# Four mixtures whose tokens are turned before they are divided by their spread

**Profile.** The page is one execution under the profiler, slowest core; times in us unless marked ns, Lnnn a source line. Parts: engine busy times, 40 slices in busy tenths (PEclk is TensorE's granted clock), DMA queues, the critical chain, the costliest instruction groups (busy, mean ns, idle before and its releaser), DMA issues.

```text
span 170.6 us, 3651 instructions; the slowest of 8 cores (170.1 to 170.6 us)
## 1 busy us (share of the span) xinstructions
PE 164.5 (96%) x1356; PEld 148.3 (87%) x1356; DVE 88.7 (52%) x344; ACT 71.2 (42%) x278; POOL 2.7 (2%) x12
## 2 busy tenths in 40 slices
PE   7999999999999999999999999999999999999993
PEld 5689799997679889889999999999788699999992
DVE  3167745569456867757465555557766720110010
ACT  3034149363234524127555647688111244434330
POOL 5000000000000000000000000000000000000000
PEclk9999999999999999999999999999999999999999
DMA  5999999999999999920799999998700000000000
GB/s 149 219 319 324 318 339 326 338 337 329 342 341 335 335 336 347 306 95 0 214 282 282 320 344 291 307 283 283 261 6 4 2 0 0 4 0 2 0 4 12
DMA packets 6286, 35.56 MB, mean 208 GB/s; under 512 B 694, under 2 KB 1276, under 8 KB 5244
## 3 DMA queue, kind: packets, MB, share of 16 engines
q1 hardware_dynamic: 6264, 35.32, 64.3%
q10 hardware_dynamic: 4, 0.00, 0.0%
HBM read 35.26 MB, written 0.05 MB: 207 GB/s over the span
## 4 chain that ended last, share of the span: by engine, by line
PE 82%; DVE 10%; DMA 3%; issue 2%; ACT 1%; SPq 0%; DVEq 0%
PE ps L620 23%; PE ps L658 23%; PE ps L662 14%; PE ps L383 3%; PE ps L378 3%; DMA shared<-patches_dram 3%; PE ps L578 2%; PE ps L451 2%; PE ps L474 2%; PE ps L494 2%; DVE st L936 2%; PE ps L425 1%; DVE xhat L930 1%; DVE h L1232 1%; PE ps L544 1%
## 5 line engine op out<-in xcount | busy, mean ns | idle before, releaser
L658 PEld LDWEIGHTS ps<-xm,ring 128*128 128x128 f32 x392 | 56.1, 191 | 2.2
L658 PE MATMUL ps<-xm,ring 128*128 128x68 f32 x392 | 55.8, 262 | 0.0
L620 PE MATMUL ps<-ring,actT 128*68 128x192 f32 x244 | 53.5, 327 | 0.0
L383 PE MATMUL ps<-filler 128*128 128x256 bf16 x207 | 28.9, 283 | 1.8 <-POOL filler L885 1.1
L620 PEld LDWEIGHTS ps<-ring,actT 128*68 128x68 f32 x244 | 28.0, 141 | 2.0 <-DVE actT L1209 0.2
L662 PE MATMUL ps<-xlow,ring 128*128 128x136 f32 x196 | 29.1, 287 | 0.0
L383 PEld LDWEIGHTS ps<-filler 128*128 128x128 bf16 x207 | 20.3, 102 | 6.7 <-DVE mv L937 2.2
L662 PEld LDWEIGHTS ps<-xlow,ring 128*128 128x128 f32 x196 | 25.1, 190 | 0.1
L813 ACT ACTIVATE gate<-ps,bias_of 128x68 f32<-128x68 f32 x65 | 15.9, 315 | 18.5 <-PE ps L658 18.4
L1232 DVE SCALAR_TENSOR_TENSOR h<-ps,cw,h 68x192 f32<-68x192 f32 x21 | 8.6, 411 | 24.6 <-PE ps L620 24.6
L840 ACT ACTIVATE actT<-ps,bias_of 128x68 f32<-128x68 f32 x48 | 10.8, 324 | 14.7 <-PE ps L658 14.6
(11 more groups left out here) (205 smaller groups left out, 162.3 us busy)
## 6 DMA issues: line engine op xcount, KB each, us to landing
ring<-W_dram SPq DMA_DIRECT2D x24, 864.0 KB, 24.5
ring<-W_dram SPq DMA_DIRECT2D x8, 1152.0 KB, 8.2
p_l<-p_l_dram SPq DMA_DIRECT2D x1, 955.0 KB, 9.2
p_l<-p_l_dram SPq DMA_DIRECT2D x1, 905.0 KB, 27.3
p_l<-p_l_dram SPq DMA_DIRECT2D x1, 595.0 KB, 6.7
ring<-W_dram SPq DMA_DIRECT2D x1, 576.0 KB, 19.4
shared<-patches_dram SPq DMA_DIRECT2D x1, 390.0 KB, 3.6
p_m<-p_m_dram SPq DMA_DIRECT2D x1, 368.0 KB, 7.8
```

The source lines that it names most:

```text
L383: pe.matmul(ps[:, bank, 0:256], filler[:, 0:128], filler[:, :], start=True, stop=True)
L620: last = pe.matmul(y_of(L, e), actT[:, U % ACT_BUFS, k * T:(k + 1) * T], wd[k], start=(b == 0), stop=(b == m["down"] - 1))
L658: last = pe.matmul(hid[:, i * T:(i + 1) * T], wu[i], xm[:, :], start=(at == 0), stop=(at == n_up - 1))
```

**Timings so far.**

| | before |
|---|---|
| median of 3 | 173.19 us |
| profiled execution, device time | 172.4 us |
| profiled execution, span of the slowest core | 170.6 us |
| TensorE matmul, busy | 164.5 us (96%), of it 28.9 us on the filler |
| VectorE, busy | 88.7 us (52%) |
| ScalarE, busy | 71.2 us (42%) |
| chain that ended last | TensorE 82%, VectorE 10%, DMA 3%, issue 2%, ScalarE 1% |
| idle time of TensorE's matmuls put down to the norms' mean and normalised tokens | 0.8 us |

**Task.**

```python
h = h + _L0_attn_ref(_layernorm(h, axis=-1), ...)
h = h + _L0_ffn_ref(_layernorm(h, axis=-1), ...)
...
h = h + _L3_ffn_ref(_layernorm(h, axis=-1), ...)
```

**Change tried.** In the mixtures alone, r is left out of what is turned. VectorE centres the first 128 columns itself, ScalarE the other 64 (written twice), and TensorE turns these centred tokens while VectorE computes r. The first unit of each mixture and the router (that of the fourth mixture excepted) are fed with the centred tokens `xc`, `xclow`. VectorE spreads r over a diagonal, one more matmul with a matrix of ones puts r of every token on all partitions, and ScalarE copies that to `rstd_row`. With it VectorE multiplies the tokens (`xm`, `xlow`) for the units from the second on, and the first unit's hidden values, from PSUM into `hid0`. The router's logits are multiplied by r in VectorE, or in the exponential. The fourth mixture's router now follows in the second unit. The filler before the turn in mixtures goes from 9 (11) to 2 matmuls.

```diff
@@ -91,7 +91,7 @@
 BUSY, BUSY_SOFT = 6, 12
 PARTS, BUSY_PARTS = (0, 3, 5), 2
 AFTER_TURN = (1, 2, 2, 2, 1, 3, 3, 2)
-BUSY_SUMS, BUSY_NORM = (5, 7, 18, 10, 18, 7, 9, 12), (9, 9, 9, 9, 9, 11, 9, 9)
+BUSY_SUMS, BUSY_NORM = (5, 7, 18, 10, 18, 7, 9, 12), (9, 2, 9, 2, 9, 2, 9, 2)
...
+RSTD_BANK, RSTD_AT, GATE_AT = 3, 3, 5
...
+        def first_hidden(L, half):
+
+            w = UNITS_OF[MOE[L]["u0"]]["h"] * T
+            return hid0[:, half * w:(half + 1) * w]
+
+        def hidden_of(L, u, half):
+
+            return hidden_psum(MOE[L]["u0"] + u, half) if u else first_hidden(L, half)
...
                 keep_busy(BUSY_NORM[n], G_BANK)
-                x = xrms if n == 5 else xhat
                 for part in range(2):
-                    pe.wait_ge(ln_ready, 2 * n + part + 1)
                     if n % 2:
-                        last = flip(ps[:, X_BANKS[part], 0:T], x[0:T, part * K0:(part + 1) * K0])
+                        if part:
+                            pe.wait_ge(centred_ready, n + 1)
+                        else:
+                            pe.wait_ge(wide_centred, n // 2 + 1)
+                        last = flip(ps[:, X_BANKS[part], 0:T], centred[0:T, part * K0:(part + 1) * K0])
                     else:
+                        pe.wait_ge(ln_ready, n + part + 1)
                         for bank in XT_BANKS[part][:2 if twice else 1]:
                             last = flip(ps[0:KC, bank, 0:T], xhat[0:T, part * KC:(part + 1) * KC])
...
                     gw = v3(f"gw{L}", 2)
-                    if L != 1:
-
-                        pe.matmul(ps[0:T, G_BANK, 0:E], ident[:, 0:T], V[f"gwb{L}"], start=True, stop=False)
-                    pe.matmul(ps[0:T, G_BANK, 0:E], xm[:, :], gw[:, 0, :], start=(L == 1), stop=False)
-                    pe.matmul(ps[0:T, G_BANK, 0:E], xlow[:, 0, :], gw[:, 1, :], start=False,
+                    pe.matmul(ps[0:T, G_BANK, 0:E], xc[:, :], gw[:, 0, :], start=True, stop=False)
+                    pe.matmul(ps[0:T, G_BANK, 0:E], xclow[:, 0, :], gw[:, 1, :], start=False,
                               stop=True).then_inc(gate_psum, 1)
...
+                    if u == 1:
+                        pe.wait_ge(xn_ready, L + 1)
+                        if L == 3:
+                            router_hidden()
+                    wide_x, low_x = (xm, xlow) if u else (xc, xclow)
...
-                        if u == j == 0:
+                        if u == 0 and at == RSTD_AT:
+                            pe.wait_ge(diag_ready, L + 1)
+                            pe.matmul(ps[:, RSTD_BANK, 0:T], ones[:, :], rstd_diag[:, :], start=True,
+                                      stop=True).then_inc(rstd_psum, 1)
+                        if u == 0 and at == GATE_AT:
                             pe.wait_ge(x1_ready, X1_TAKEN.index(n) + 1)
-                            if L == 3:
-                                router_hidden()
-                            else:
+                            if L < 3:
                                 gate_logits()
                         if j < 0:
-                            last = pe.matmul(hid[:, i * T:(i + 1) * T], wu[i], xm[:, :], start=(at == 0),
+                            last = pe.matmul(hid[:, i * T:(i + 1) * T], wu[i], wide_x[:, :], start=(at == 0),
...
-                    if L == 3 and u == 0:
+                    if L == 3 and u == 1:
...
             def centre(n):
 
                 sc_.wait_ge(mean_ready, n + 1)
-                last = act_(centred[0:T, 0:D], stream(n), ACT.Identity, bias=mv[0:T, 0:1], scale=-1.0)
                 if n % 2:
-                    last = act_(centred[0:T, D:256], stream(n)[:, K0:D], ACT.Identity, bias=mv[0:T, 0:1], scale=-1.0)
-                last.then_inc(centred_ready, 1)
+                    if STREAM_BANK[n] is not None:
+                        sc_.wait_ge(wide_centred, n // 2 + 1)
+                    act_(centred[0:T, K0:256].rearrange("p (a b) -> p a b", a=2),
+                         stream(n)[:, K0:D].unsqueeze(1).broadcast_to([T, 2, K1]), ACT.Identity,
+                         bias=mv[0:T, 0:1], scale=-1.0).then_inc(centred_ready, 1)
+                else:
+                    act_(centred[0:T, 0:D], stream(n), ACT.Identity, bias=mv[0:T, 0:1],
+                         scale=-1.0).then_inc(centred_ready, 1)
                 if n in SAVED_BY_ACT:
                     act_(h[0:T, :], stream(n), ACT.Copy).then_inc(h_saved, 1)
-                if n == 5:
-                    sc_.wait_ge(factors_of_rstd, n + 1)
-                    act_(rstd5[0:T, :], nt[0:T, 6:7], ACT.Copy, scale=nt[0:T, 12:13]).then_inc(rstd_ready, 1)
 
             def take_x(n):
                 if n % 2:
                     sc_.wait_ge(xT_psum, 2 * n + 1)
                     scale = V["nscale"][:, 0:1] if n == 5 else 1.0
-                    act_(xm[:, :], ps[:, X_BANKS[0], 0:T], ACT.Copy, scale=scale).then_inc(x_ready, 1)
+                    act_(xc[:, :], ps[:, X_BANKS[0], 0:T], ACT.Copy, scale=scale).then_inc(x_ready, 1)
+                    if n == 5:
+                        sc_.wait_ge(factors_of_rstd, n + 1)
+                        act_(rstd5[0:T, :], nt[0:T, 6:7], ACT.Copy, scale=nt[0:T, 12:13]).then_inc(rstd_ready, 1)
+                    sc_.wait_ge(rstd_psum, n // 2 + 1)
+                    act_(rstd_row[:, :], ps[:, RSTD_BANK, 0:T], ACT.Copy).then_inc(rstd_row_ready, 1)
...
+                def router_relu():
...
-                        act_(sc[0:T, 0:E], ps[0:T, G_BANK, 0:E], ACT.Exp, scale=-1.0).then_inc(gate_out, 1)
+                        act_(sc[0:T, 0:E], ps[0:T, G_BANK, 0:E], ACT.Exp, scale=rstd[0:T, :]).then_inc(gate_out, 1)
...
+                def hidden_there(u, half):
+
+                    if u:
+                        sc_.wait_ge(h_psum, u0 + u + 1)
+                    else:
+                        sc_.wait_ge(h_scaled, 2 * L + half + 1)
...
+                    if L == 3 and u == 0:
+                        router_relu()
+                        gate_exp()
...
+                if n % 2:
+                    ts(centred[0:T, 0:K0], x_in[:, 0:K0], mv[0:T, 0:1], -1.0, ALU.subtract,
+                       ALU.mult).then_inc(wide_centred, 1)
...
+                if n % 2 == 0:
+                    dve.wait_ge(centred_ready, n + 1)
+                    normalise(xhat, D)
+                    return
+                factors = nt[0:T, 5 + w:6 + w], nt[0:T, 11 + w:12 + w]
+                ts(rstd_diag[0:T, :], ident[0:T, 0:T], *factors, ALU.mult, ALU.mult).then_inc(diag_ready, 1)
+                if n < 7:
+                    stt(out=rstd[0:T, :], in0=factors[0], scalar=-1.0 if n == 3 else 1.0, in1=factors[1], op0=ALU.mult,
+                        op1=ALU.mult).then_inc(rstd_taken, 1)
+
+            def add_normalised(n):
+
                 dve.wait_ge(centred_ready, n + 1)
-                if w == 1:
-                    normalise(xhat, 0, 256 if n % 2 else D)
-                    return
-                normalise(xrms, 1, 256)
-
+                dve.wait_ge(wide_centred, n // 2 + 1)
                 dve.wait_ge(rstd_ready, 1)
-                stt(out=h[0:T, :], in0=centred[0:T, 0:D], scalar=rstd5[0:T, :], in1=x_in,
+                stt(out=h[0:T, :], in0=centred[0:T, 0:D], scalar=rstd5[0:T, :], in1=stream(n),
...
+            def scale_tokens(n):
+
+                dve.wait_ge(rstd_row_ready, n // 2 + 1)
+                dve.wait_ge(x_ready, x_taken(n, 0))
+                dve.wait_ge(x1_ready, X1_TAKEN.index(n) + 1)
+                tt(xm[:, :], xc[:, :], rstd_row[:, :], ALU.mult)
+                tt(xlow[:, :, :], xclow[:, :, :], rstd_row[:, :].unsqueeze(1).broadcast_to([128, 2, T]),
+                   ALU.mult).then_inc(xn_ready, 1)
...
                     dve.wait_ge(cw_ready, L + 1)
 
                 if L >= 2:
+                    if L == 3:
+                        scale_hidden()
                     dve.wait_ge(gate_psum, L + 1)
+                    if L == 2:
+                        dve.wait_ge(rstd_taken, L + 1)
+                        link(stt(out=lg[0:T, 0:E], in0=logits, scalar=rstd[0:T, :], in1=V["gwb2"][0:T, :], op0=ALU.mult,
+                                 op1=ALU.add))
+                        logits = lg[0:T, 0:E]
                     dve.tensor_copy(candidates, logits)
                     link(dve.max(top_values[:, 8 - top:16 - top], logits))
 
                     ts(nmx, top_values[:, 8 - top:9 - top], -1.0, None, ALU.mult).then_inc(gate_in, 1)
+                    if L == 2:
+                        scale_hidden()
                     link(dve.match_replace(field, top_values[:, 0:8], field, MARK))
                     dve.wait_ge(gate_out, L + 1)
...
-                    dve.tensor_reduce(nmx, logits, AX, ALU.max, negate=True).then_inc(gate_in, 1)
+                    dve.wait_ge(rstd_taken, L + 1)
+                    link(stt(out=lg[0:T, 0:E], in0=logits, scalar=rstd[0:T, :], in1=V["gwb0"][0:T, :], op0=ALU.mult,
+                             op1=ALU.add))
```

(89 more changed lines are left out.)

**Estimate beforehand.** It took VectorE's chain to bound each mixture's norm and TensorE's own work the inside of a mixture. Savings of 0.55 + 0.85 + 0.2 + 0.7 = 2.3 us, with an allowance for small waits, gave 171.1 us, range 169.8 to 172.7.

**After the run.** Faster: a run takes 1.4% less time than it did.

The changed kernel takes 170.51 us (median of 4, 170.29 to 170.97) against 173.16 us before. The ratio is 0.9862 with a 95% interval of 0.9833 to 0.9891: 2.4 us less, between 1.9 and 2.9. One of the four executions before, of 199.79 us, was in the chip's slower state: the median of 173.16 us takes it in, the ratio leaves it out. The forecast was 171.1 us, with a change within 2% as the likeliest outcome.

A forecast was written before the change was run, and what follows sets the result against it.

The forecast's parts named there:

- The chain at the norm: At a mixture's norm the end hangs on VectorE's chain; in the second mixture the turn starts 0.9 us earlier.
- The cost of the centring in VectorE: Centring 128 columns at a mixture's norm costs about what the old product's first half takes up to the turn, 0.4 us.
- First mixture: Saves less, about 0.6 us, because ScalarE saves the stream ahead of copying the turned tokens; 0.55 in the sum.
- Third mixture, start: At the third mixture's norm, with its longer polynomial, the start comes up to 1.3 us earlier.
- Third mixture, what remains: Only 0.2 us gained, since VectorE was already the limit between gates, first activations and down projection.
- The others have slack there: Mixtures other than the third have slack at the first activations, where VectorE gets extra work; no size given.
- VectorE's added work: Before the activations, VectorE gets about 1.9 us more work per mixture, less 0.6 for the old product.
- The matmul that spreads r: An added TensorE matmul in each mixture, costing 0.15 us each time.
- The sum: Savings over the four mixtures: 0.55 + 0.85 + 0.2 + 0.7 = 2.3 us, nearly 1.4%.
- The allowance for small waits: Something unsized taken off the 2.3 us saving for small waits, giving 171.1 us for the whole kernel.
- The strongest way to the other side: VectorE's extra work delays every mixture's first activations 0.3 to 0.4 us, TensorE waits, time 174.5 us; no separate chance given.

**Why the prediction was right.**

The main cause of the measured outcome: in each mixture the turn and the first unit no longer wait for the reciprocal root. In the second mixture the first unit starts 0.97 us after the mean is known, before it was 1.92 us; TensorE has no slack there, so the stage became 0.74 us shorter (0.95 less 0.22 for the matmul that spreads r), and the four mixtures together 2.27 us. The whole kernel went from 173.16 to 170.51 us. With the change kept but the old nine (eleven) filler matmuls put back ahead of the turn, the kernel took 172.85 us, just what the kernel before took beside it (172.87). With the filler cut alone, and the turn still waiting for the product with r, the cores at full clock took in each mixture what they took before, and the kernel took 176.16 us, because other cores ran stretches at half the clock. It needs both: the tokens ready early, and nothing in front of them in TensorE's queue.

Point by point:

- **The chain at the norm.** The forecast read that the end hangs on VectorE's chain at each norm and that the turn would come 0.9 us earlier in the second mixture. It came 0.95 us earlier. Right.
- **The cost of the centring in VectorE.** Put at 0.4 us from the first half of the old product, it is 0.28 us from `h` and 0.35 us where the stream lies in PSUM. The Trainium skill, page "VectorE: DVE Perf Modes", section "Why PSUM operands drop a tier", says that a PSUM source takes an fp32 operation of this kind down from two elements per cycle to one; at 128 elements and the 0.96 GHz of the page's section "Specifications" that is an estimate of 67 ns. The trace agrees: 347 against 282 ns.
- **First mixture.** Forecast 0.6 us at the start of the unit and 0.55 for the stage, because ScalarE saves the stream before it copies the turned tokens. The unit started 0.68 us earlier after the mean and the stage gained 0.53. ScalarE's copy of the turned tokens did come later, 1.54 us after the norm's statistics began against 1.33 in the third mixture, where nothing is saved first.
- **Third mixture, start.** Forecast up to 1.3 us earlier; it was 1.1. The part left out: here, as in the first mixture, the stream lies in one PSUM bank, and the kernel lets ScalarE centre its columns only after VectorE has (71.60 against 71.16 us), so the second turn and the copy of the first wait behind that. The Trainium skill, page "PSUM — Partial Sum Buffer", section "PSUM bank collisions raise a hardware error", says that two engines must not access the same bank at the same partitions at one time, and that the hardware holds neither back but reports an error, so the program has to keep them apart. The trace shows the two centrings one after the other; no run here shows the error.
- **Third mixture, what remains.** Forecast 0.2 us, measured 0.26. The reading was that VectorE was the limit already (gates ended, clipping began at once), so that its added work would eat the head start. So it was: TensorE now waits 0.56 us for the first activations, and ScalarE had the values to be clipped ready 0.51 us before VectorE's queue got to them. With the product of the hidden values left out in this mixture the wait vanished, the stage took 49.91 instead of 50.50 us, and the kernel 170.03 us.
- **The others have slack there.** The forecast said so without a row. With the product left out everywhere, the first and fourth mixture changed by no more than 0.07 us against the changed kernel: right, and shown. The second took 0.24 us longer, for a reason that stays open; that nothing is lost there rests on the profile of the changed kernel, which has no wait of TensorE for activations but the one in the third.
- **VectorE's added work.** Put at about 1.9 us a mixture less 0.6, that is 1.3. The durations of its operations add up to 97.6 us before and 103.2 after, 1.4 a mixture. The time in which it was busy rose by 3.9 us in all, 1.0 a mixture, since operations that follow each other overlap (the two products of the tokens show 0.23 and 0.29 us but take 0.43 together).
- **The matmul that spreads r.** Put at 0.15 us from no row, it took 0.22 in the second mixture (49.25 to 49.47 in the chain) and 0.27 in the third. Mis-sized, and too small to matter.
- **The sum.** Forecast 0.55 + 0.85 + 0.2 + 0.7 = 2.3 us by mixture; measured 0.53, 0.74, 0.26 and 0.74, together 2.27. That the sum is nearer than its terms is in part luck. The 0.85 for the second mixture does not come out of the forecast's own figures: 0.9 less 0.15 is 0.75, and 0.74 was measured. The 0.2 and the 0.7 came without a working, and both were a little small. The allowance for small waits that brought the forecast to 171.1 us was not needed.

The strongest way to the other side was that VectorE's extra work would delay the first activations in every mixture by 0.3 to 0.4 us beyond the old times, and TensorE with them. It didn't happen: the profile shows a new wait of TensorE for activations in the third mixture alone. There a wait of 0.56 us took half of the 1.1 us, and the first down projection still started 0.30 us earlier after the norm than before.

**What to carry to other kernels.**

Where a factor is one number for each row, it commutes with the matmul: feed the matmul what is ready, and multiply afterwards. The gain is the length of the chain that is passed by, but only as far as the engine that now does the extra product has slack before its next consumer; read that from the row in which the first consumer starts, stage by stage. And whatever was put in the queue to bridge the old wait has to be cut to the length of the new one, together with it: kept, it took the whole gain here, and cut alone it made the kernel some 3 us slower.

**What the runs showed of the hardware.**

The filler was more than a stand-in for idle time. With it cut and the wait left in place, TensorE stood idle at the mixtures' norms for 0.9 us three times and 1.3 us once, and the kernel took 176.16 us instead of 172.87, although it ran the same instructions less 30 fillers. In the profiled execution five of the eight cores fell to the lower clock level, 1.2 GHz, seven times in all, each time in a mixture behind such a wait, and each time that mixture took about 1.6 us longer. On one core the fall came about 2 us after a gap of 0.86 us. In each of the other four executions two or more cores had a mean granted clock of 0.99 or less; over 13 executions of the kernel with the full filler no core was under 0.998. The Trainium skill, page "TensorE: Matmul & The Clock Gate", section "What's actually happening", says that a monitor sets the clock by how busy TensorE has been recently; the trace agrees, at 0.50 granted after the gap. In the changed kernel, with two fillers and waits of up to 0.2 us at the mixtures' norms and 0.56 us at one down projection, all cores of the profiled execution show 1.000.

ScalarE reads the scaled hidden values from SBUF a little slower than the unscaled from PSUM: three biased copies took 0.84 us against 0.73.
